# Weight loads re-ordered, router logits turned two chunks sooner, scan steps behind a tile's values, in a two-MoE plus Mamba block

## The diff under test

Five edits. The warm-up loop of TensorE has four matmuls for six. The first gate weights are issued ahead of the rest of the first half's x. Expert 0's weights leave the early list: gate and up are issued by ScalarE after tile 1, down in tile 3 ahead of expert 1's weights. The router's logits are turned after two chunks of tile 1's gate product, for four. On VectorE the first scan step of the first tile of each scan comes behind the tile's products, for ahead of them.

```diff
-FILL = 6
+FILL = 4
...
-        EARLY = (E + 1, 0)
+        EARLY = (E + 1,)
         ALL, GATES, DOWN = (0, 1, 2), (0, 1), (2,)
-        LATE = {3: ((2, ALL),), 4: ((3, ALL), (4, ALL)), 5: ((5, GATES),),
+        LATE = {1: ((0, GATES),), 3: ((2, ALL),), 4: ((3, ALL), (4, ALL)), 5: ((5, GATES),),
                 6: ((5, DOWN), (6, DOWN), (7, DOWN))}
-        LATE_MID = {3: ((1, ALL),), 6: ((6, GATES), (7, GATES))}
+        LATE_MID = {3: ((0, DOWN), (1, ALL)), 6: ((6, GATES), (7, GATES))}
...
             sp.dma_start(ident[:, :], ident_in).then_inc(s_ident, 16)
+            sp.dma_start(gate[0], gate[1]).then_inc(s_w[E][0], 16)
             sp.dma_start(xres[:, 1:TT, :], x_in[P:HALF, :].rearrange("(t p) h -> p t h", p=P)).then_inc(s_xin1, 16)
-            sp.dma_start(gate[0], gate[1]).then_inc(s_w[E][0], 16)
             sp.dma_start(up[0], up[1]).then_inc(s_w[E][1], 16)
...
                     first_use(1, 1)
-                    gate_up(1, None, 0, 4)
+                    gate_up(1, None, 0, 2)
                     turn_logits(0)
-                    gate_up(1, None, 4, 8).then_inc(s_gate, 1)
+                    gate_up(1, None, 2, 8).then_inc(s_gate, 1)
...
                     for n in range(start, last):
                         ahead, behind = half_states(start, n, 0), half_states(start, n, 1)
-                        if n == start:
-                            ahead, behind = behind[:1], behind[1:]
                         states(ahead, h)
                         body(n)
                         states(behind, h)
```

## What the kernel has to compute

```python
def _L0_ffn_ref(x, w_router, wg, wu, wd, sg, su, sd):     # E=8 experts, TOPK=2, H=256, I=640, NSH=2 shared
    xt = x.reshape(-1, h)                                 # T = 1024 tokens
    logits = jnp.einsum('th,eh->te', xt, w_router)
    scores = jax.nn.sigmoid(logits)
    topk_w, topk_i = jax.lax.top_k(scores, TOPK)
    ...                                                   # comb: weights of the two chosen experts
    gate = jax.nn.silu(jnp.einsum('th,eih->tei', xt, wg))
    up = jnp.einsum('th,eih->tei', xt, wu)
    expert_out = jnp.einsum('tei,ehi->teh', gate * up, wd)
    out = jnp.einsum('te,teh->th', comb, expert_out)
    ...                                                   # plus the same gated MLP for the two shared experts

def _L0_attn_ref(x, A_log, D, W_xproj):                   # state-space scan, D_INNER=256, D_STATE=16
    ...
        h = A_bar * h + B_bar * x_t[..., None]
        y_t = jnp.einsum('bdn,bn->bd', h, C_t) + D * x_t

    x = x + 0.5 * _L0_ffn_ref(_layernorm(x), ...)
    x = x + _L0_attn_ref(_layernorm(x), ...)
    x = x + 0.5 * _L0_ffn_ref(_layernorm(x), ...)
```

## Baseline

| | before |
|---|---|
| median of 3 runs | 509.38 us (508.45 to 509.9) |
| profiled execution: its own time / span | 509.41 us / 507.6 us |
| TensorE busy | 497.9 us, 98% |
| VectorE busy | 321.5 us, 63% |
| GpSimd busy | 229.2 us, 45% |
| ScalarE busy | 150.7 us, 30% |
| share of the chain that ended last | PE 87%, DMA 6%, DVE 2%, issue 2%, POOL 1% |
| mean granted TensorE clock | 0.999 |

### Its profile

One profiled execution on the slowest core, in us unless ns is written; L12 is line 12 of the kernel. 1 busy time (PEld: TensorE's weight loads), 2 busy tenths in 40 slices (PEclk: granted clock), 3 DMA queues, 4 the chain that ended last, 5 costly groups with the idle time before them and its releaser, 6 DMA issues.

```text
span 507.6 us, 11511 instructions
## 1 busy us (share of the span) xinstructions
PE 497.9 (98%) x4606; PEld 415.3 (82%) x4607; DVE 321.5 (63%) x615; ACT 150.7 (30%) x314; POOL 229.2 (45%) x206
## 2 busy tenths in 40 slices
PE   6999999999999999999999999999999999999997
PEld 6898996568979999657899799975589999955696
DVE  4745327123747999998679399999977533522225
ACT  1111122221155444454112644445522111112210
POOL 1060000503216999997354289999930651000041
PEclk9999999999999999999999999999999999999999
DMA  8958998501405445540121435665300242210022
GB/s 246 386 209 307 399 389 314 186 25 45 134 24 138 126 127 156 135 127 22 54 69 48 122 100 128 139 153 139 72 24 2 74 108 59 78 38 16 19 58 77
DMA packets 43494, 64.37 MB, mean 127 GB/s; under 512 B 9872, under 2 KB 26640, under 8 KB 43440
## 3 DMA queue, kind: packets, MB, share of 16 engines
q1 hardware_dynamic: 31120, 37.00, 26.2%
q10 hardware_dynamic: 9088, 18.09, 9.5%
q0 software_dynamic: 3232, 8.53, 5.3%
HBM read 46.95 MB, written 16.65 MB: 125 GB/s over the span
## 4 chain that ended last, share of the span: by engine, by line
PE 87%; DMA 6%; DVE 2%; issue 2%; POOL 1%; SPq 0%; ACT 0%; POOLq 0%; DVEq 0%
PE ps L573 40%; PE ps L600 20%; PE ps L588 14%; PE ps L613 7%; DMA bcb<-bc_rows 2%; PE ps L624 2%; DMA xg_rows<-region,pos 2%; PE ps L619 1%; DMA w_gu<-in_sg 1%; PE ps L753 1%; DMA bc_rows<-hh 1%; POOL xg_rows L1046 1%; POOL region L1084 1%; DVE ps L1170 0%; PE ps L658 0%
## 5 line engine op out<-in xcount | busy, mean ns | idle before, releaser
L573 PEld LDWEIGHTS ps<-xnp,w_gu 128*128 128x128 f32 x1280 | 147.8, 192 | 9.4 <-issue 4.8
L573 PE MATMUL ps<-xnp,w_gu 128*128 128x128 f32 x1280 | 151.0, 276 | 3.0 <-DMA w_gu<-in_sg 2.2
L1120 DVE SCALAR_TENSOR_TENSOR hb<-hb,ps 128x640 f32<-128x640 f32 x68 | 55.4, 814 | 117.5 <-ACT hb L855 117.3
L600 PE MATMUL ps<-w_dn,hb 128*128 128x256 f32 x520 | 121.8, 380 | 0.0
L600 PEld LDWEIGHTS ps<-w_dn,hb 128*128 128x128 f32 x520 | 94.8, 191 | 11.0 <-issue 0.4
L855 ACT ACTIVATE hb<-ps 128x640 f32<-128x640 f32 x68 | 47.6, 700 | 177.6 <-PE ps L573 163.6
L573 PEld LDWEIGHTS ps<-xt,w_gu 128*128 128x128 f32 x800 | 92.4, 192 | 1.1 <-issue 0.2
L573 PE MATMUL ps<-xt,w_gu 128*128 128x128 f32 x800 | 92.8, 275 | 0.0
L1170 DVE TENSOR_TENSOR_SCAN ps<-ps,region 128x512 f32<-128x512 f32 x64 | 78.3, 1223 | 7.7 <-POOL region L1084 6.4
L1098 POOL TENSOR_TENSOR xna<-xna,hh 128x512 f32<-128x512 f32 x64 | 81.8, 1279 | 2.3 <-DVE hh L1175 2.3
L1064 POOL DMA_INDIRECT region<-yg_rows,pos x32 | 30.6, 957 | 110.2 <-DMA yg_rows<-ob 89.3
(11 more groups left out here) (109 smaller groups left out, 267.8 us busy)
## 6 DMA issues: line engine op xcount, KB each, us to landing
bcb<-bc_rows SPq DMA_DIRECT2D x22, 512.0 KB, 5.1
region<-bc_rows SPq DMA_DIRECT2D x10, 512.0 KB, 5.1
w_gu<-in_wg ACTq DMA_DIRECT2D x7, 640.0 KB, 8.6
w_gu<-in_wu ACTq DMA_DIRECT2D x7, 640.0 KB, 10.3
w_dn<-in_wd ACTq DMA_DIRECT2D x7, 640.0 KB, 12.8
yg_rows<-ob SPq DMA_DIRECT2D x20, 128.0 KB, 4.1
xg_rows<-bcb SPq DMA_DIRECT2D x1, 2176.0 KB, 11.7
xg_rows<-bcb ACTq DMA_DIRECT2D x1, 2176.0 KB, 15.1
```

What stands on the lines that cost most here:

```text
L573: last = nc.tensor.matmul(gup(p)[:, c * P:(c + 1) * P], w_gu4[:, e, k, c * P:(c + 1) * P], x, start=(k == 0), stop=(k == KC - 1))
L600: ins = nc.tensor.matmul(outp(p), hb[:, p, c * P:(c + 1) * P], w_dn4[:, e, c, :], start=(c == 0), stop=(c == IC - 1))
L1120: nc.vector.scalar_tensor_tensor(out=h, in0=h, scalar=1.0, in1=gup(p)[:, 0:I], op0=ALU.add, op1=ALU.mult).then_inc(s_a, 1)
```

## Measured

About level: a run takes 0.33% less time than it did.

| | before | after |
|---|---|---|
| median | 509.02 us (508.45 to 509.99, 13 runs) | 507.78 us (505.93 to 508.32, 13 runs) |
| ratio after / before | | 0.9967, 95% interval 0.9956 to 0.9978 |
| profiled execution: its own time / span | 509.41 / 507.6 us | 507.77 / 506.0 us |
| TensorE busy | 497.9 us | 499.0 us |

The account below looks back on a forecast made before the run. The prediction took TensorE, busy for 98% of the span, as the bound, with only its few waits to win back. Its terms, 0.2 - 0.7 - 0.9 - 0.8 = -2.2 us, gave 507.3 us from 509.4, range 506.0 to 508.9 us.

Parts of the forecast that it names:

- The sum: Whole kernel: 0.2 - 0.7 - 0.9 - 0.8 = -2.2 us, so about 507.3 us from 509.4.
- Each wait won back should stay won, because dense matmuls follow: TensorE over the whole span: busy for 98% of it, so every removed wait was to shorten the kernel lastingly.
- The shorter warm-up: nothing: Start: the warm-up ends before TensorE's first turn (transpose) in either case, so fewer warm-up matmuls change nothing.
- The rest of x lands where the gate did, at about 8.4 us, and 0.2 us are lost: Start: gate weights land about 1 us sooner, but later x delays statistics by 2.8 us, turns to about 12.3 us.
- The ranks: Routing: logits turned 0.9 us sooner cover TensorE's 0.68 us wait for the ranks; 0.7 us won.
- The routed rows: Routing: without expert 0's 1.9 MB SyncE's queue empties some 5 us sooner; TensorE's 0.88 us wait for first routed rows goes.
- The scan: Scans' first tiles: products ahead of the first scan step remove TensorE's waits of 0.43 and 0.41 us; 0.8 us won.

## Afterwards

### Why the prediction was nearly right, and where it was not

The main cause of the measured gain (ratio 0.9967, medians 509.02 and 507.78 us) is the edit on VectorE: with the products of the scan's first tile ahead of the first scan step, TensorE no longer waits for the rows that VectorE updates. That edit alone took 1.65 us off (507.36 against 509.01 us, ratio 0.9963), as much as the five together; 1.37 us of it show in the trace at the two scans. The other four won about 1.7 us by the traces and lost about 1.4.

- **The sum.** It was 2.2 us off 509.4 us, which is 507.2 and not the 507.3 us that were forecast; measured were 507.78 us, inside the range, and the two spans differ by 1.6 us. That it came so near is in part luck: a loss of 0.96 us that the sum did not have was made up for in part by 0.57 us more than forecast at the scans.
- **"Each wait won back should stay won, because dense matmuls follow"** failed, and is the larger miss. Of the 1.39 us that stood at 41 us, 0.96 went between tiles 6 and 7. There ScalarE issues four weight loads and then copies the rows that TensorE has turned for tile 8. The last two issues took 0.64 and 0.63 us before the change and 1.19 and 1.82 us after it, and the copy started at 64.50 us, 3.70 us behind the turn. When they were issued, seven earlier loads of ScalarE had not landed, where it was six before the change. Expert 0's gate and up weights were not among them, as they had landed by 32.87 us; its down weights (0.66 MB, issued at 39.30 us) stood ahead of the others in a queue that moves some 14 MB between 40 and 80 us, while all DMA together runs at about 400 GB/s. So expert 4's up weights landed 0.96 us later (64.13 for 63.17 us), while tile 6 came 1.38 us sooner. The prediction had looked for where TensorE waits, but not for what ScalarE would have to do behind its issues. With two issues put behind the copy, and nothing else, the 7.82 us between the two tiles came back, and no weight was late: what cost the time was the place of the issues. With expert 0's weights back in the early loads the four issues took 0.64 us at most, and 7.81 us passed. The added load is not needed for long issues, though: in two kernels without it, in which TensorE did not wait for the first routed rows, the last issue took 1.25 and 1.64 us, which cost nothing and 0.2 us.
- **"The shorter warm-up: nothing"** failed. The prediction had looked only at whether the warm-up ends before the first turn. In the profiled execution the first gate product took 5.55 us for 3.84 us, which used up the 1.40 us by which it began sooner. With six warm-up matmuls back the product took 3.81 us and the kernel 506.84 us (averages 506.71 against 507.42 us). With four put into the kernel before, the product took 5.85 us, so no other edit is needed for it, but the kernel's median rose by 0.3 us only, with an interval that touches 1. In all, of four profiled executions with four matmuls three had a slow product (5.55, 5.63 and 5.85 us) and one ran it at full speed; of four with six none was slow (3.81 to 3.93 us). The times fit: the changed kernel ran from 505.93 to 508.32 us in 13 runs, the two kernels with the early gate weights and six matmuls stayed within 0.7 us in five each. That the fast ones of the 13 are those with a fast product is not shown.
- **"The rest of x lands where the gate did, at about 8.4 us, and 0.2 us are lost"** was right in its end (0.31 us) by a wrong way: the rest of the input x was in use at 7.33 us, and the first gate weights landed at 6.3 us, 2.1 us sooner and not 1. Two other executions of the old order of DMAs had the weights at 7.0 and 8.9 us, so TensorE's wait of 2.19 us for them was itself partly a matter of the execution. The late x did not set the turns at 12.46 us, as in an execution with a fast product they ran at 11.20 us; the slow product did.
- **The ranks**, 0.68 us forecast, gave 0.88. **The routed rows**, 0.88 us forecast, gave 0.82, but that expert 0's move did it is not shown. TensorE's wait for them came back with 0.2, 0.6 and 0.4 us in three kernels that kept the move, and it was absent in two kernels with expert 0's weights loaded early as before (GpSimd's fifth scatter waited 2.02 and 1.16 us there, 2.92 before the change and 2.02 after it). With expert 0's weights back in the early loads and all else changed, it was 1.00 us and the kernel took 506.89 us, so no gain of the move shows in the time.
- **The scan**, 0.8 us forecast, gave 0.70 and 0.67 us: the mechanism held, and the term was mis-sized, since the waits of 0.43 and 0.41 us in the profile count only TensorE's idle time. At the first scan the last pass ahead of the wait started at 160.03 us and the next at 160.74 us, where passes in a row start 0.11 us apart, and the first one behind the wait took 0.10 us longer than the others: together 0.70 us.

With six warm-up matmuls and the copy ahead of two issues, the two losses taken away at once, the kernel took 505.96 us (ratio 0.9946).

The Trainium skill, "TensorE: Matmul & The Clock Gate", Part 1, says that the engine's slow clock is its default and activity releases it, and that the moment varies between executions of one kernel. The traces agree: of executions with the same warm-up and the same first loads one has full clock on record from 10.73 us and ran the first product in 5.55 us, and one has it from 5.68 us and ran the product at full speed from its first pass.

The Trainium skill, "DMA: Bandwidth & Descriptors", section "Issuing engines are not separate DMA queues", says that another issuing engine only saves sequencer time for starting a DMA, usually little beside the DMA. The trace agrees as long as few loads are in line, 0.55 to 0.7 us an issue against 4 us or more to the landing; where the queue was fullest an issue took up to 1.82 us, and as ScalarE had a copy to do next, it was that time which counted.

### What to carry to other kernels

A DMA issue takes time of the engine that issues it (0.55 to 0.7 us here), and more of it when many of its loads have not landed (1.2 and 1.8 us here with seven); a load moved to a computing engine belongs behind the copies that another engine waits for, and the place to check is not where the load was but where the queue is fullest. Whether warm-up matmuls suffice is read from the rate of the first real product, in more than one execution, and not from whether they end in time; with too few the times spread more (505.93 to 508.32 us here). Keep a ledger of one recurring instruction through both traces: it finds at once the stretch that gives a gain back, where sums over the span hide it.

### What the runs showed of the hardware that was not expected

- The warm-up, and in some executions half of the first gate product, run at half rate, and a table by stretches shows a granted clock of 1.00 all the same. Eight warm-up passes of 256 columns took 3.75 us, 0.47 us each, where ten of a down product take 2.32 us, 0.23 us each. That is the rate of the lower of the two clock levels, 1.2 against 2.4 GHz. The changed kernel (first line) and the kernel with expert 0's weights early (second) in the stretch from 8 to 10 us, as PE (passes), PEld, DVE, ACT and POOL busy, granted clock, DMA share and GB/s:

```profile
8.00:10.00 2.00, 2.00 (x12) 2.00 (x11) 0.95 (x7) 0.00 (x0) 0.87 (x1) 1.00 1.05 247
```

```profile
8.00:10.00 2.00, 1.75 (x16) 1.56 (x15) 0.95 (x7) 0.00 (x0) 0.87 (x1) 1.00 0.99 262
```

  The first does 12 passes in 2.00 us of busy time, the second 16 in 1.75. In the changed kernel the passes start 0.21 us apart up to 10.6 us and 0.11 us apart behind it, and the first record of a granted clock in its trace, full clock, stands at 10.73 us. So the 1.00 from 8 to 10 us is no measurement: that stretch has no record. The rate is read from the passes.
- The moment of that first record, full clock, differs widely: 4.72, 4.97, 6.70 and 7.82 us in four executions with six warm-up matmuls, and 5.68, 10.73, 10.83 and 11.34 us in four with four. In each the passes behind it run at full rate. The warm-up of six took 4.28, 4.41, 5.26 and 5.46 us.
- All issues of ScalarE's weight loads that took 1 us or more had seven or eight of its earlier loads not yet landed; with six or fewer none took over 0.95 us. Some with seven still took 0.6 us.
